# Reciprocal softmax sums of seven self-attention units a layer through DRAM instead of through TensorE

## What was changed

For units 0 to 6 of every layer (28 of the 64) the 8 matmuls and ScalarE's copy are left out. SP instead writes the 1,024 reciprocals of the unit to DRAM, transposed, four bytes at a time; waits until they are there; and reads each head's 512 values back into 64 partitions of `recT`, in two transfers of 128 KB. VectorE's multiplication stays in its step and waits for these transfers. Units 7 to 15 keep the old way. `sums` and `recs` have their two inner dimensions exchanged. SP's weight loads keep their order and their waits, and are placed among the sends by step.

```diff
+NEAR = tuple(range(7, 16))
+
+def rows_sent(n):
+    return sum(i % (2 * UNITS) not in NEAR for i in range(n + 1))
...
-                    spread=[units[i] for i, t in SPREAD.items() if t == s],
+                    spread=[units[i] for i, t in SPREAD.items() if t == s and i in NEAR],
...
-        sums = sb("sums", [P, 4, TB, 2])
-        recs = sb("recs", [P, 4, TB, 2])
+        sums = sb("sums", [P, 4, 2, TB])
+        recs = sb("recs", [P, 4, 2, TB])
...
+        dram_r = nc.dram_tensor("dram_r", [4, 2, TB, P], F32)
...
+            def send_rows(u):
+
+                i = u.n % 4
+                sp.wait_ge(q.rec_ready, u.n + 1)
+                sp.dma_start(dram_r[i].rearrange("e t p -> p (e t)"), recs[:, i, :, :].rearrange("p e t -> p (e t)"),
+                             allow_slow_non_contiguous=True).then_inc(q.rec_out, 16)
+                sp.wait_ge(q.rec_out, 16 * rows_sent(u.n))
+                if u.n >= 2:
+                    sp.wait_ge(q.heads_ready, u.n - 1)
+                for e in range(2):
+                    sp.dma_start(recT[e * DH:e * DH + DH, u.n % 2, :],
+                                 dram_r[i, e].rearrange("t p -> (t p)").partition_broadcast(DH)).then_inc(q.spread_in, 16)
+
+            def loads(l, s):
+                if l and s == 3:
...
+                if s == 34:
...
+                if l + 1 < LAYERS and s == 36:
...
+                if l + 1 < LAYERS and s == 42:
...
+            for step in ORDER.steps:
+                if step.unit:
+                    last = step.before and step.before.unit
+                    if last and step.k == 0 and last.n % (2 * UNITS) not in NEAR:
+                        send_rows(last)
+                    loads(step.unit.l, step.g % 48)
...
             def normalise(u):
-                dve.wait_ge(q.spread_ready, u.n + 1)
+                if u.n % (2 * UNITS) in NEAR:
+                    dve.wait_ge(q.spread_ready, u.n + 1 - rows_sent(u.n))
+                else:
+                    dve.wait_ge(q.spread_in, 32 * rows_sent(u.n))
                 dve.wait_ge(q.weighed, u.n + 1)
...
             def spread_out(u):
-                act.wait_ge(q.spread_full, u.n + 1)
+                act.wait_ge(q.spread_full, u.n + 1 - rows_sent(u.n))
```

More of the change, by code:

```diff
@@ L151, in pieces @@
                 j, at = self.stage[b]
+            if what == "spread" and 2 * UNITS - 1 not in NEAR:
+                continue
             out.append(Piece(what, at, b, j, unit, first[j] if what == "first" else last, bank if what == "up" else bank[0], last or first or what in EARLY))
@@ L387, in decoder @@
             spread_ready = sem("spread_ready")
+            rec_out = sem("rec_out")
+            spread_in = sem("spread_in")
             mv_ready = sem("mv_ready")
@@ L520, in _ @@
             load_ff(0)
-            for l in range(LAYERS):
-                if l:
+            def send_rows(u):
[11 more added lines that the diff above has]
+                if l and s == 3:
                     sp.wait_ge(q.y_ready, made["cout", l - 1, 1, 0])
@@ L529, in _ @@
                     load_ff(l)
-                if l + 1 < LAYERS:
+                if s == 34:
                     sp.wait_ge(q.roped, made["q", l, 1, PAIRS - 1])
                     sp.wait_ge(q.v_ready, made["v", l, 1, TB - 1])
-                    load_self(l + 1)
+                    if l + 1 < LAYERS:
+                        load_self(l + 1)
+                    else:
+                        load_expert0(0, 0)
+                if l + 1 < LAYERS and s == 36:
                     sp.wait_ge(q.y_ready, made["sout", l, 1, 0])
                     load_sout(l + 1)
+                if l + 1 < LAYERS and s == 42:
                     sp.wait_ge(q.v_ready, made["cv", l, 0, 2 * B - 1])
@@ L538, in _ @@
                     load_cross(l + 1)
[L539 to L542, removed]
+            for step in ORDER.steps:
[4 more added lines that the diff above has]
+                    loads(step.unit.l, step.g % 48)
+                for p in step.pieces:
+                    if p.what == "out" and 2 * UNITS - 1 not in NEAR:
+                        send_rows(p.step.unit)
             sp.wait_ge(q.y_ready, made["down", LAYERS - 1, 1, 0])
@@ L1175, in exps @@
                         ins = c.activation(to[:, w], bank[i][:, w], ACT.Exp, bias=tops[:, g % 4, e, t:t + 1],
-                                           accum_out=sums[:, n, 2 * k + t, e:e + 1])
+                                           accum_out=sums[:, n, e, 2 * k + t:2 * k + t + 1])
                     ins.then_inc(q.probs_ready, 1)
@@ L1179, in exps @@
                     c.activation(to, bank[i][:, :], ACT.Exp, bias=tops[:, g % 4, e, 0:1], scale=-1.0,
-                                 accum_out=sums[:, n, k, e:e + 1]).then_inc(q.probs_ready, 1)
+                                 accum_out=sums[:, n, e, k:k + 1]).then_inc(q.probs_ready, 1)
             def turned_out(step, half):
@@ L1465, in spread @@
                     for e in range(2):
-                        ins = mm(bank[7][rows_of(e), t * P:(t + 1) * P], recs[:, u.n % 4, t, e:e + 1].broadcast_to([P, DH]),
+                        ins = mm(bank[7][rows_of(e), t * P:(t + 1) * P], recs[:, u.n % 4, e, t:t + 1].broadcast_to([P, DH]),
                                  ident[:, :], start=True, stop=True)
```

## The program it belongs to

```python
for l in range(4):
    h = rmsnorm(x, sg[l])
    x = attn_block(h, h, sWq[l], sWk[l], sWv[l], sWo[l], sbo[l], pe_q, pe_q, mask) + x
    h = rmsnorm(x, cg[l])
    x = attn_block(h, chunked_seq, cWq[l], cWk[l], cWv[l], cWo[l], cbo[l], pe_q, pe_k, None) + x
    h = rmsnorm(x, fg[l])
    x = gelu(h @ fW1[l] + fb1[l]) @ fW2[l] + fb2[l] + x

# in attn_block, for each batch and head
sim = q @ k.T                      # q scaled, both rotated
a = softmax(sim, axis=-1)          # here: exp(sim - max), with the row sums kept apart
out = a @ v                        # here: divided by the row sums after this product
```

## Baseline

| what | value |
|---|---|
| time, median of 3 | 1397.63 us |
| profiled execution, its own time | 1397.06 us |
| span of its profile | 1395.0 us |
| PE busy | 1255.1 us, 90% |
| DVE busy | 710.3 us, 51% |
| ACT busy | 742.3 us, 53% |
| chain that ended last, share of PE | 83% |
| granted TensorE clock, mean | 0.955 |
| spreads, first to last | 97.4 to 993.7 us |

### Profiler output for the unedited kernel

One profiled execution on the slowest core, in us unless ns is written; L12 is line 12 of the kernel. 1 busy time (PEld: TensorE's weight loads), 2 busy tenths in 40 slices (PEclk: granted clock), 3 DMA queues, 4 the chain that ended last, 5 costly groups with the idle time before them and its releaser, 6 DMA issues.

```text
span 1395.0 us, 21171 instructions
## 1 busy us (share of the span) xinstructions
PE 1255.1 (90%) x7630; PEld 754.9 (54%) x7630; DVE 710.3 (51%) x2061; ACT 742.3 (53%) x1897; POOL 399.2 (29%) x379
## 2 busy tenths in 40 slices
PE   4499998989999898999989899998759995898898
PEld 2244555554455464445556445465449993454687
DVE  6665554356555435555543555644334115675454
ACT  1176666637666654765664576665323444364332
POOL 1343332254332316324321633422220101110100
PEclk8599999999999999999999999999969998899799
DMA  4000000010000001000000000000011100000010
GB/s 142 0 1 0 24 1 9 23 29 2 0 24 8 2 24 29 1 1 23 9 24 8 16 1 1 16 2 1 1 56 31 38 25 0 1 1 1 9 35 24
DMA packets 27096, 22.49 MB, mean 16 GB/s; under 512 B 4342, under 2 KB 22131, under 8 KB 26995
## 3 DMA queue, kind: packets, MB, share of 16 engines
q1 hardware_dynamic: 26995, 21.14, 5.2%
HBM read 20.60 MB, written 0.52 MB: 15 GB/s over the span
## 4 chain that ended last, share of the span: by engine, by line
PE 83%; DVE 9%; POOL 3%; ACT 2%; issue 1%; DMA 0%; SPq 0%; DVEq 0%; POOLq 0%
PE bank L1455 13%; PE bank L1414 10%; PE bank L1433 8%; PE bank L1474 7%; PE bank L1486 6%; PE bank L1466 4%; PE bank L1631 4%; PE bank L1430 4%; PE bank L1407 3%; PE bank L1479 3%; PE bank L1569 2%; PE bank L1571 2%; PE bank L1570 2%; PE bank L1847 2%; PE bank L1538 1%; PE bank L1735 1%
## 5 line engine op out<-in xcount | busy, mean ns | idle before, releaser
L798 DVE CUSTOM_DVE_ANT_0 bank<-bank,maskrow 128x512 f32<-128x512 f32 x256 | 172.3, 715 | 151.5 <-PE bank L1414 151.3
L1179 ACT ACTIVATE probs<-bank,tops 128x512 f32<-128x512 f32 x256 | 174.3, 685 | 128.0 <-DVE tops L798 127.9
L612 POOL TENSOR_TENSOR rot<-rot,sin 128x512 f32<-128x512 f32 (+1 forms) x112 | 134.3, 1199 | 376.2 <-DVE rot L787 376.2
L1191 ACT ACTIVATE KA<-bank 128x512 f32<-128x512 f32 x256 | 139.1, 600 | 31.8 <-PE bank L1433 31.8
L1414 PE MATMUL bank<-QA 64*128 64x512 f32 x512 | 146.6, 653 | 7.7 <-DVE rot L787 7.0
L1433 PEld LDWEIGHTS bank<-ident,probs 128*128 128x128 f32 x1024 | 116.8, 141 | 54.4 <-issue 45.5
L1433 PE MATMUL bank<-ident,probs 128*128 128x128 f32 x1024 | 134.7, 274 | 2.3 <-ACT Vs L1156 2.3
L1455 PE MATMUL bank<-KA,Vs 128*64 128x512 f32 x512 | 135.4, 615 | 0.0
L1175 ACT ACTIVATE probs<-bank,tops 128x154 f32<-128x154 f32 x256 | 95.5, 383 | 57.1 <-DVE tops L795 56.6
L614 POOL TENSOR_TENSOR QA<-rot 128x512 f32<-128x512 f32 x96 | 121.8, 1269 | 7.5
L786 DVE TENSOR_TENSOR rot<-bank,cos 128x512 f32<-128x512 f32 (+1 forms) x112 | 73.8, 659 | 74.3 <-PE bank L1474 55.6
(11 more groups left out here) (250 smaller groups left out, 2191.5 us busy)
## 6 DMA issues: line engine op xcount, KB each, us to landing
f<-in_fW SPq DMA_DIRECT2D x8, 256.0 KB, 3.1
Vc<-in_wup SPq DMA_DIRECT2D x8, 192.0 KB, 2.5
wk<-in_sWk SPq DMA_DIRECT2D x4, 256.0 KB, 2.8
wq<-in_sWq SPq DMA_DIRECT2D x4, 256.0 KB, 3.2
wv<-in_sWv SPq DMA_DIRECT2D x4, 256.0 KB, 4.1
wo<-in_sWo SPq DMA_DIRECT2D x4, 256.0 KB, 3.7
ck<-in_cWk SPq DMA_DIRECT2D x4, 256.0 KB, 2.7
cv<-in_cWv SPq DMA_DIRECT2D x4, 256.0 KB, 3.1
```

The lines of the kernel that those rows point to most:

```text
L612: g.tensor_tensor(turned, turned, tab, ALU.mult).then_inc(q.pool_step, 1)
L798: v.tensor_tensor_reduce(bank[i][:, :], bank[i][:, :], maskrow[:, u.b * S:(u.b + 1) * S], -SCALE, 3.0e38, ALU.add, ALU.min, tops[:, g % 4, ...
L1179: c.activation(to, bank[i][:, :], ACT.Exp, bias=tops[:, g % 4, e, 0:1], scale=-1.0, accum_out=sums[:, n, k, e:e + 1]).then_inc(q.probs_rea ...
L1191: c.activation(turned_self(u)[:, half, :, k * P:(k + 1) * P], bank[4 + half][:, :].rearrange("p (c t) -> p c t", t=P), ACT.Copy).then_inc( ...
```

## Measured

Change in run time: -0.33%.

Over 20 runs each the kernel takes 1392.97 us (1388.2 to 1398.05) with the change and 1397.64 us (1395.76 to 1399.26) without it. The ratio is 0.9967, with a 95% interval from 0.9958 to 0.9977: 4.7 us faster, where some 25 us were forecast. The span over which the runs scatter has grown from 3.5 to 9.9 us.

The account below looks back on a forecast made before the run. TensorE was taken to set the pace in the self-attention steps. Removing 28 spreads at 0.80 to 1.06 us gives 22.4 to 29.7 us, middle 25: 1397.6 - 25 = 1372.6, predicted as 1373 us, range 1366 to 1381.

Parts of the forecast that it names:

- What the spread is worth on TensorE: Self-attention steps of 28 units: taking the spread's matmuls off TensorE gives back 0.80 to 1.06 us each, 22.4 to 29.7 us.
- That nothing else would set the pace: Self-attention steps: TensorE sets the pace, while VectorE and ScalarE idle in every step; ScalarE's copy was not on the path.
- The time that the detour may take: From the reciprocals to VectorE's multiplication: 15.7 us, about 15 once the step is shorter.
- The time that the detour does take: Reciprocals through DRAM into recT: 2.8 us pieces, 2.8 latency, 2.8 reading back, together 8.4, with SP's issues perhaps 10.
- The way to the other side: Four-byte writes make the detour 18 us; VectorE waits 3 us, TensorE 2, per unit: 1429 us; slower by over 0.2%: 0.09.

## Review

### Why the forecast of 1373 us was wrong

The main cause: the reciprocals come back too late. The write of 1,024 neighbouring 4-byte values to DRAM takes 10.0 us on average from issue to landing; with the reads behind it the detour takes 13.8 to 15.7 us where it is waited for, and four of the seven units of a layer have only 11.9 to 13.0, the first 14.2. VectorE then waits for the reads (38.8 us in all), and with it TensorE, which needs bank 6 back. The number that shows it: with that write alone changed, to 128 rows of 32 bytes, it lands in 1.4 us at the median and the kernel takes 1369.5 us instead of 1393.0.

**What the spread is worth on TensorE** was forecast as 0.80 to 1.06 us for each of 28 units, 22 to 30 us. This held. The product before the spread and the group behind it overlap by about 0.1 us in the trace of before, as all neighbouring groups do there, so that the distance of 1.88 us between their starts shrinks to 1.00 and not to 1.08: that is why 0.87 and not 0.80 is given back. With neither spread nor detour in the 28 units the kernel takes 1372.95 us against 1397.81, or 0.89 us a unit, and from each such unit to the next its trace moves forward by another 0.87 us.

**That nothing else would set the pace** held too: with the spread and the detour gone, maxima, exponentials and copies keep up, and TensorE has 83% of the chain that ended last, as before.

**The time that the detour may take** was the first step that failed. The forecast read 15.7 us between the reciprocals and the multiplication from one unit, the sixth of its layer (unit 5, counted from 0), whose reciprocals are taken in a step of 5.5 us where its neighbours last 4.0. In the trace of before, unit 0 has 15.1 us, units 1, 2 and 3 have 13.9, unit 6 has 12.7, and only units 4 and 5 have as much as 16.6 and 15.7. Each loses 0.87 of it with the spread: in the kernel with the write in rows of 32 bytes, where nothing waits for the detour, the seven have 14.2, 13.0, 13.0, 13.0, 15.8, 14.9 and 11.9 us. One row stood for seven units, and it was one of the two with the most time. With only units 4 and 5 of each layer sent, the kernel takes 1388.3 us (1385.6 to 1392.1 in four runs), and each of the eight sends brings its full 0.87 us in the trace.

**The time that the detour does take** was the second. It was put at 8.4 us, at most 10: 2.8 for the pieces, 2.8 for the write's own latency, 2.8 to read back 256 KB. The reads took 3.3 us each at the median and 3.4 to 6.1 us from the issue of the first to a multiplication that waited for them. The write took 8.7 to 11.4 us instead of 5.6, and that is most of the error. The slowest reads that were waited for, 5.9 to 6.1 us, are those of unit 6 in three of the four layers: SP issues three transfers of weights right behind them, and the bytes of all five move in the same microseconds. No run moved these loads away, so their part is not shown. The term was built from the time that an engine spends on a packet, and that was, if anything, put too high. The transfers between a write's issue and its landing, from the view of DMA in 40 slices of 0.22 us (share busy in tenths, then packets; the 9 near the end is a single packet of another queue, the one for instructions):

```profile
DMA  0000477100000000000000000000000900000000
...
q1 hardware_dynamic: 1040, 0.00, 5.3%
```

All the pieces have passed the engines 1.8 us after the issue, in under 1 us: 5.3% of 16 engines over 8.9 us is 7.5 us for 1,040 packets, 7 ns each, against the 43 ns of the forecast. What follows is 7 us in which no engine moves anything of it and the semaphore does not come. The Trainium skill, page "DMA: Bandwidth & Descriptors", section "Anatomy of one DMA" (told there of transfers issued by GpSimd), says that the semaphore is only raised once the last byte is confirmed landed in the target memory, and that this receipt is most of a transfer's fixed cost. The trace agrees in so far as the time lies behind the last packet; the receipt itself it does not show. The Trainium skill puts the fixed cost at about 2 us there, and this write takes 10; the measurement decides. In its section "Rules for kernel authors" the same page of the Trainium skill says that a strided last dimension becomes one descriptor for each element, which the 1,040 packets bear out.

What stretches the wait is the neighbourhood. The same 1,024 values written 64 bytes apart land in 2.6 us (that kernel took 1372.2 us), while half as many side by side still need 8.2 us (1376.8 us). The Trainium skill, page "DMA: Bandwidth & Descriptors", section "Specifications", says that below 512 bytes a transfer reads, modifies and writes. All these pieces are below it, the rows of 32 bytes too, so that size alone does not tell the slow write from the fast ones. What happens in the memory when the values lie side by side, no trace here shows; it stays open, and so does the spacing at which it ends.

**Whether the write's traffic itself hurts** was not in the forecast's sum, rightly: with every write issued but the reads, of a constant input, not waiting for it, the kernel takes 1370.7 us. What comes right behind the write is not free of it in every unit, though: in that kernel the reads of units 1, 3 and 5 move most of their bytes only 10.5 to 13.5 us after the write's issue, and only because these units have 13.0 us and more does that cost so little.

**The way to the other side** that the forecast named, a detour of 18 us with TensorE standing 2 us in each of 28 units, was right in its wait and wrong in its reason. It had packets of three times the forecast's cost and a slow issue; a packet took 7 ns and the issue 0.37 us, and the time lay behind them. The detour took 13.8 to 15.7 us, so that the wait ate most of the gain and no more.

**The sum as it was.** 28 x 0.87 = 24.4 us came off TensorE. The kernels in which the detour is gone or in time take 1369.5 to 1373.0 us; the change as it stands takes 1393.0, so 20 to 24 us went back into the wait for `recT`, 0.7 to 0.8 us a unit. (These kernels differ among themselves by up to 3.5 us, but not in the units: with the detour gone as with the rows of 32 bytes, each moves forward by 0.87 us.) The wait passes from unit to unit: in the first layer the multiplications of units 0 to 6 stand 0.9, 0.9, 1.0, 0.0, 2.2, 3.4 and 1.2 us ahead of before, and that of unit 7 stands 2.5. The wide units 4 and 5 gain, and unit 6, which has the least time, gives most of it back. The runs also scatter over 9.9 us instead of 3.5. That the transfer's latency in the chain does this is not shown: with only units 4 and 5 sent no multiplication waits for a transfer, and four runs scatter over 6.6 us.

### What to carry to other kernels

Before work goes from an engine to a transfer, list the time between producer and consumer for every instance, take the shortest, and subtract what the change itself takes out of it; one instance read from a timeline is not enough. Price a transfer from issue to the landing of its semaphore and not by the engines' time for its packets, above all a scattered write to DRAM that something waits for. Do not write single 4-byte values side by side to DRAM: write rows (32 bytes were enough here), or set the values apart (64 bytes were enough here; less was not tried); and where only some instances have the time, send only those.

### What the runs showed of the hardware

- A write of 1,024 single 4-byte values leaves the engines within 2 us, yet its semaphore comes after 8.7 to 11.4 us when the values lie side by side in DRAM (8.3 to 10.6 where only two units a layer send), and after 2.3 to 3.7 us when they lie 64 bytes apart. 512 values side by side need 7.8 to 9.7 us. 128 rows of 32 bytes let the reads go after 1.4 us at the median, 3.3 at most.
- Reads of a constant input that SP issued 0.4 us behind such a write, side by side, without waiting for it, moved their bytes within 4.5 us of the write's issue in units 0, 2, 4 and 6 of each layer, but for the most part only 10.5 to 13.5 us after it in units 1, 3 and 5. The cause of the difference is open.
- At the head of a layer, after TensorE had stood still for 2.33 us, the same group of 8 score matmuls takes 2.0 us at a granted clock of 1.00 (2.4 GHz) or 3.6 us at 0.54 (1.2 GHz). Which of the two it is changes from layer to layer and from kernel to kernel, though the six matmuls and the two stops right ahead of it are the same. Such groups moved the profiled span with two sends a layer by 3.2 us, nearly half as much as its eight sends did.
